# Re-planned pair products in a two-half embedding tower: 48 row steps in place of 56, an earlier function table and lookup ids

### Which function is being tuned?

```python
BATCH, FIELDS, EMB = 512, 32, 64            # 496 pairs of fields, D1 = 256
e = jnp.stack([tbl_f[ids[:, f]] for f in range(32)], axis=1)     # 512 x 32 x 64
rows, cols = np.triu_indices(32, k=1)
p, q = e[:, rows, :], e[:, cols, :]
pij = jnp.einsum('bpe,dpe,bpd->bp', p, kernel, q)   # kernel: 64 x 496 x 64
z = pij @ W.T + b                                   # W: 256 x 496
h = jnp.concatenate([z, dense_ctx], axis=1)         # 512 x 272
h = jnp.maximum(h @ W_top1 + b_top1, 0.0)           # 512
h = jnp.maximum(h @ W_top2 + b_top2, 0.0)           # 256
y = h @ W_top3                                      # 512 x 1, all float32
```

### What was edited?

It changes which blocks go by rows: in the first half 8 blocks (16 row steps) in place of 12 (24 row steps), in the second half 16 blocks (32 row steps) as before, partly others. The first half's row steps are no longer spread at about one for each pair step, but are emitted as soon as their couple's first pair step has been emitted. The first half's rows then fill one chunk of 128 instead of 192 rows in two. VectorE reduces one row step of the first half and seven of the second (before: seven and four), GpSimd none and thirteen (one and fourteen); the rest is ScalarE's, fifteen and twelve (sixteen and fourteen), one quarter per step at most instead of one per 0.8 steps. Couples are transposed one step sooner and may be moved back to a summing up to three steps earlier; the first half's dense layers move to steps with a summing where one is within four steps. In the lookup the ids of the second and third couple are loaded ahead of their tables, ScalarE runs one Square on the identity's first row before its ids are awaited, VectorE zeroes the row sums at the start, and after every two compares it waits for those to be done.

```diff
+LOOKUP_LOADS = ((0, "ids"), (0, "table"), (1, "ids"), (2, "ids"), (1, "table"), (2, "table"))
+COMPARES_AT_ONCE = 2
-ROW_BLOCKS = (((8, 1), (9, 1), (10, 1), (11, 1), (12, 1), (12, 2), (13, 1), (13, 2), (14, 1), (14, 2), (15, 1), (15,
-               2)),
-              ((4, 0), (6, 0), (7, 0), (8, 0), (9, 1), (10, 0), (11, 0), (11, 1), (12, 1), (12, 2), (13, 0), (13, 2),
+ROW_BLOCKS = (((8, 1), (10, 1), (11, 1), (12, 1), (12, 2), (13, 2), (14, 1), (15, 1)),
+              ((4, 0), (6, 0), (7, 0), (8, 1), (9, 1), (10, 0), (11, 0), (11, 1), (12, 0), (12, 1), (13, 1), (13, 2),
                (14, 0), (14, 1), (14, 2), (15, 0)))
-ROW_FROM = (17, 0)
-ROW_RATE = (1.05, 2.55)
+ROW_FROM = (14, 3)
+ROW_RATE = (3.8, 2.0)
-PART_STEPS = 0.8
-DVE_ROWS_AT = ((1, 6, 8, 13, 17, 19, 20), (7, 11, 13, 21))
-POOL_ROWS_AT = ((14,), (0, 3, 4, 5, 9, 15, 17, 18, 20, 22, 24, 26, 28, 30))
-GATHER_LEAD = 20
+PART_STEPS = 1.0
+DVE_ROWS_AT = ((9,), (1, 3, 5, 8, 21, 22, 27))
+POOL_ROWS_AT = ((), (0, 9, 12, 14, 15, 16, 17, 19, 23, 24, 28, 29, 30))
+GATHER_LEAD = 25
-MLP_AT = (15, 22, 27, 40, 44)
+MLP_AT = (1, 14, 35, 42, 45)
-COUPLE_LEAD = 3
+BEHIND = 3
+MLP_SNAP = 4
+COUPLE_LEAD = 4
@@ row_chunks
-    return [(SUM_CHUNKS + c, min(P, ROWS[h] - c * P)) for c in range(-(-ROWS[h] // P))]
+    return [(SUM_CHUNKS + c, P) for c in range(-(-ROWS[h] // P))]
@@ make_plan
-            behind = [k for k in range(at - 2, at + 1) if any(item[0] == "sums" for item in after.get(k, []))]
+            behind = [k for k in range(at - BEHIND, at + 1) if any(item[0] == "sums" for item in after.get(k, []))]
+    for h, mlp_at in layers:
+        done = -1
+        for at, name in mlp_at:
+            behind = [k for k in range(at, at + MLP_SNAP) if k > done and any(
+                item[0] == "sums" for item in after.get(k, []))]
+            done = behind[0] if behind else max(at, done + 1)
+            due(done, *name)
...
@@ sync
-            for c in range(LOOKED_UP):
-                own = slice(0 if c == 0 else lookup_ids(c).start, lookup_ids(c).stop)
-                sp.dma_start(lookup_sb[:, own], lookup_in[:, own]).then_inc(lookup_in_loaded[c], 16)
-                sp.dma_start(tbl[:, c], lookup_tables[c]).then_inc(tables_loaded[c], 16)
+            for c, part in LOOKUP_LOADS:
+                if part == "ids":
+                    own = slice(0 if c == 0 else lookup_ids(c).start, lookup_ids(c).stop)
+                    sp.dma_start(lookup_sb[:, own], lookup_in[:, own]).then_inc(lookup_in_loaded[c], 16)
+                else:
+                    sp.dma_start(tbl[:, c], lookup_tables[c]).then_inc(tables_loaded[c], 16)
@@ scalar
+            act.wait_ge(ident_ready, 1)
+            nc.scalar.activation(y_sb[:, 0:P], ident[0:1, :], ACT.Square).then_inc(table_loaded, 1)
+            act.wait_ge(table_loaded, 1)
@@ vector
+            nc.vector.memset(row_sums[:, :, :], 0.0).then_inc(rows_zeroed, 1)
+            dve.wait_ge(rows_zeroed, 1)
             for m in range(LOOKUP_BY_ACT):
                 dve.wait_ge(lookup_in_loaded[m], 16)
                 for c in range(LOOKUP_BLOCKS):
+                    if c and c % COMPARES_AT_ONCE == 0:
+                        dve.wait_ge(onehot_ready, m * LOOKUP_BLOCKS + c)
                     nc.vector.tensor_scalar(onehot[c][m], lookup_sb[:, lookup_ids(m)], row_of[:, c:c + 1], None,
                                             ALU.is_equal).then_inc(onehot_ready, 1)
```

More of the change, by code:

```diff
@@ L185, in due @@
         after.setdefault(step, []).append(item)
-    last, reduced = HALVES - 1, 0.0
+    last, reduced, layers = HALVES - 1, 0.0, []
     for h in range(HALVES):
@@ L209, in make_plan @@
             late = max(0, rows_due + 1 - base - N_STEPS - MLP_AT[0])
+            mlp_at = []
             for at, name in zip(MLP_AT, names):
[L211 to L215, removed]
+                mlp_at.append((max(base + N_STEPS + at + late, mlp_at[-1][0] + 1 if mlp_at else 0), name))
+            layers.append((h, mlp_at))
     for h in range(HALVES):
@@ L222, in make_plan @@
             at = max(h * N_STEPS + first_steps(h)[c] - lead, at)
-            behind = [k for k in range(at - 2, at + 1) if any(item[0] == "sums" for item in after.get(k, []))]
+            behind = [k for k in range(at - BEHIND, at + 1) if any(item[0] == "sums" for item in after.get(k, []))]
             due(at if near or not behind else behind[-1], "couple", h, c, count)
             c += count
+    for h, mlp_at in layers:
[5 more added lines that the diff above has]
+            due(done, *name)
+            if name[0] == "z_early":
+                due(done, "z_late", h)
+            elif name[0] == "dense":
+                due(done, "h1", *name[1:])
     plan = [("lookup", 0, c) for c in range(LOOKED_UP)]
@@ L399, in build @@
         squared = sem("squared")
+        table_loaded = sem("table_loaded")
         onehot_by_act = sem("onehot_by_act")
@@ L403, in build @@
         ident_ready = sem("ident_ready")
+        rows_zeroed = sem("rows_zeroed")
         sel_ready = sem("sel_ready")
```

### What did one profiled run look like?

The page is one execution under the profiler, slowest core; times in us unless marked ns, Lnnn a source line. Parts: engine busy times, 40 slices in busy tenths (PEclk is TensorE's granted clock), DMA queues, the critical chain, the costliest instruction groups (busy, mean ns, idle before and its releaser), DMA issues.

```text
span 223.3 us, 4614 instructions
## 1 busy us (share of the span) xinstructions
PE 213.1 (95%) x1414; PEld 119.2 (53%) x1414; DVE 170.0 (76%) x165; ACT 145.1 (65%) x1022; POOL 162.3 (73%) x212
## 2 busy tenths in 40 slices
PE   6976899998999999999999999999999999999996
PEld 6742746564455355545664456556462834455583
DVE  2901768879999999999997970969799499998120
ACT  0496110023999999999996951576698487898221
POOL 5877777777777777877777788887878898985000
PEclk9999999999999999999999999999999999999999
DMA  6931617478555546242633524206550603200000
GB/s 181 402 91 24 214 27 237 129 253 272 188 189 151 138 111 206 65 136 66 190 58 104 144 90 117 92 6 131 154 155 16 210 2 106 81 4 0 0 0 0
DMA packets 11305, 26.45 MB, mean 118 GB/s; under 512 B 3153, under 2 KB 3793, under 8 KB 11282
## 3 DMA queue, kind: packets, MB, share of 16 engines
q1 hardware_dynamic: 7570, 22.37, 30.9%
q0 software_dynamic: 3712, 3.81, 8.2%
HBM read 26.16 MB, written 0.00 MB: 117 GB/s over the span
## 4 chain that ended last, share of the span: by engine, by line
PE 72%; POOL 10%; issue 7%; DVE 7%; DMA 2%; ACT 1%; DVEq 0%
PE ps L744 24%; PE ps L737 21%; PE ps L766 13%; POOL emb L489 10%; PE ps L775 4%; DVE prod L617 3%; PE ps L821 3%; PE ps L831 3%; PE ps L709 3%; DVE row_prod L607 2%; DMA emb<-in_tbl,ids_sb 1%; DMA ids_sb<-in_ids 1%; DVE row_sums L623 1%; PE ps L720 1%; DVE dense_w L648 0%
## 5 line engine op out<-in xcount | busy, mean ns | idle before, releaser
L489 POOL DMA_INDIRECT emb<-in_tbl,ids_sb x116 | 113.3, 977 | 35.6 <-issue 33.5
L552 ACT ACTIVATE row_prod<-row_prod 128x64 f32<-128x64 f32 x480 | 114.8, 243 | 14.4 <-DVE row_prod L607 14.3
L617 DVE TENSOR_TENSOR prod<-ps,et 128x1024 f32<-128x1024 f32 x72 | 85.4, 1219 | 34.3 <-PE ps L744 34.1
L552 ACT ACTIVATION_READ_ACCUMULATOR row_prod<-row_prod 128x1 f32 x480 | 90.9, 189 | 0.0
L744 PE MATMUL ps<-et,kw 64*128 64x256 f32 x576 | 74.5, 390 | 1.4 <-ACT et L537 0.7
L744 PEld LDWEIGHTS ps<-et,kw 64*128 64x128 f32 x576 | 53.7, 186 | 27.5 <-issue 24.3
L607 DVE TENSOR_TENSOR row_prod<-ps,emb 128x1024 f32<-128x1024 f32 x56 | 66.4, 1218 | 0.7 <-PE ps L737 0.6
L737 PE MATMUL ps<-kw,et 64*128 64x512 f32 x224 | 58.5, 614 | 1.2 <-DVE row_prod L607 0.8
L506 POOL TENSOR_TENSOR row_prod<-row_prod 128x512 f32<-128x512 f32 (+4 forms) x75 | 45.4, 605 | 4.8
L766 PE MATMUL ps<-prod,sel 128*32 128x512 f32 (+1 forms) x320 | 34.9, 556 | 0.0
L737 PEld LDWEIGHTS ps<-kw,et 64*128 64x128 f32 x224 | 19.6, 185 | 22.6 <-issue 21.8
(11 more groups left out here) (40 smaller groups left out, 70.2 us busy)
## 6 DMA issues: line engine op xcount, KB each, us to landing
kw<-in_k_chunks SPq DMA_DIRECT2D x32, 512.0 KB, 3.6
emb<-in_tbl,ids_sb POOLq DMA_INDIRECT x116, 2.8
emb<-in_lookup_tables SPq DMA_DIRECT2D x3, 512.0 KB, 5.4
w_sb<-in_w_t SPq DMA_DIRECT2D x2, 768.0 KB
w_sb<-in_w SPq DMA_DIRECT2D x2, 512.0 KB
pij<-in_lookup_in SPq DMA_DIRECT2D x2, 256.0 KB, 5.0
pij<-in_lookup_in SPq DMA_DIRECT2D x1, 264.0 KB, 3.0
w1d_raw<-in_w_dense SPq DMA_DIRECT2D x1, 256.0 KB, 4.5
```

Source lines behind the costliest of these rows:

```text
L489: pool.indirect_dma_start(emb[:, bt, (2 * c + x) * D:(2 * c + x + 1) * D], None, tables[f], bass.IndirectOffsetOnAxis(ids_sb[:, f, bt:bt + ...
L552: last = nc.scalar.activation(pairs, pairs, ACT.Copy, accum_out=row_sums[:, h * HBT + STEPS[h][i][4], row:row + 1])
L617: nc.vector.tensor_tensor(prod[:, a % PROD_SLOTS, :, :].rearrange("p j (g b) -> p j g b", b=HB), t.rearrange("p j (g b) -> p j g b", b=HB) ...
```

### How long did it take before?

| | before |
|---|---|
| median of three runs | 224.99 us (224.67 to 226.79) |
| profiled execution | 226.17 us, span in the trace 223.3 us |
| TensorE matmul busy | 213.1 us, 95% |
| VectorE busy | 170.0 us, 76% |
| ScalarE busy | 145.1 us, 65% |
| GpSimd busy | 162.3 us, 73% |
| pair steps, contraction (L744) | 72 steps, 74.5 us busy |
| rows steps, contraction (L737) | 56 steps, 58.5 us busy |
| summing pair steps (L766) | 34.9 us busy |
| granted TensorE clock | 1.00 in every slice |

### What was expected?

The prediction took VectorE to bound the first half (87 us) and TensorE the second. From 225 us it took 5 for VectorE's relief and 0.5 for the lookup: 219.5 us, range 215 to 224.5.

### Faster or slower?

The edit saved 0.65% of the run time.

The changed kernel takes 223.26 us (222.80 to 224.49, 11 runs) against 225.28 us (224.52 to 226.79, 11 runs): ratio 0.9935, 95% interval 0.9914 to 0.9956. By the ratio it is faster by 0.65%, which is 1.5 us; the two medians lie 2.0 us apart. 5.5 us were forecast. The profiled execution took 222.8 us, its span 221.0 us.

What follows compares the result with a forecast made beforehand.

Steps and rivals of the forecast that it cites:

- The lookup is worth 0.5 us, since the gathers do not come sooner.: Lookup: TensorE waits 2.3 us for ScalarE, but soon after 0.5 us for a gathered couple; 0.5 us gain counted.
- The first half is VectorE's: 87 us against 77, so six reductions less are worth 5 of their 7.3 us.: First half: VectorE needs 87 us, TensorE 73 plus some 4 of transposes; bursts not all hidden, so 5 of 7.3 counted.
- Eight more pair steps add 3.7 us to TensorE.: First half: summing 8 more pair steps at 0.46 us adds 3.7 us to TensorE, leaving both engines about 80 to 82.
- The second half sheds about 1 us and absorbs three more reductions.: Second half: TensorE sheds one chunk of row sums, about 1 us; three more reductions, 3.6 us, fall into VectorE's free time.
- The way to the other side that the prediction named: TensorE really full in first half, 3.7 us added, and second-half slots held: about 229 us; slower by over 1%: 0.10.
- the held slots in the second half: Second half: VectorE's three more reductions hold up slots; named with a full TensorE as giving about 229 us.

### Why was the prediction wrong?

The prediction said 219.5 us, range 215 to 224.5 us, almost all of the gain from relieving VectorE in the first half. The direction was right, the reason was not: the kernel takes 223.26 us, and the gain comes from the start. That this lies inside the stated range is luck, since the term that brought the gain was counted at 0.5 us and the new plan, counted at 5 us, brought nothing that could be measured.

**The main cause.** With the changed start alone (the order of the lookup's loads, ScalarE's early Square and VectorE's pauses), on the old plan of steps, the kernel took 222.84 us against 224.91 us (ratio 0.9921, 0.9900 to 0.9942), as fast as the whole change. With the new plan alone it took 225.19 us (ratio 1.0002, 0.9978 to 1.0025). The whole measured gain is in the start. All eight traces show how (us; "to z" is from the first product to the first half's first dense layer):

| kernel | ScalarE's first compare | first product | waits for gathered couples | to z |
|---|---|---|---|---|
| before | 10.01 | 21.62 | 0.5 | 111.47 |
| old plan, pauses alone | 10.10 | 21.72 | 0 | 110.91 |
| old plan, changed start | 7.96 | 19.58 | 0.2 | 111.17 |
| old plan, six short reductions | 10.83 | 22.45 | 0 | 110.26 |
| new plan, old start | 11.09 | 22.71 | 0 | 112.24 |
| changed | 7.36 | 18.99 | 0.9 | 113.31 |
| changed, no pauses | 7.74 | 19.36 | 1.5 | 113.83 |
| changed, 1.84 us of summing left out | 7.52 | 19.14 | 1.0 | 111.47 |

In every one the first product starts 11.6 us after ScalarE's first compare, whatever the gathers did. Less the waits for gathered couples, the stretch to z takes 110.9 to 111.0 us on the old plan and 112.2 to 112.4 us on the new one (leaving aside the two kernels with work cut out).

**"The lookup is worth 0.5 us, since the gathers do not come sooner."** This step failed: in the changed kernel the first product starts 2.63 us sooner. ScalarE's first compare starts 2.65 us sooner, for two reasons. Before, ScalarE's 1.28 us table load stood behind the ids of the third couple:

```profile
8.71 1.28 ACT L523 ACT_TABLE_LOAD   x1 [8.71 <-DMA pij<-in_lookup_in]
10.01 1.33 ACT L523 ACTIVATE row_prod<-pij 128x512 f32<-128x512 int32 x2
```

After, the load is done long before them, and they land 1.35 us sooner (in the traces with the new order of loads at 7.4 to 8.0 us, with the old order at 8.7 to 9.8 us):

```profile
0.73 1.28 ACT L538 ACT_TABLE_LOAD   x1 [0.73 <-PEq L911]
...
7.36 1.34 ACT L545 ACTIVATE row_prod<-pij 128x512 f32<-128x512 int32 x2 [5.02 <-DMA pij<-in_lookup_in]
```

The prediction let a wait of 0.5 us for a gathered couple stop this gain. In the trace that it read the chain of waits does run over the gathers up to that wait, at 32 us, but they were late there because one of them was held. In that trace one early gather took 3.66 us and ended at 7.12 + 3.66 = 10.78 us, while VectorE's sixteen compares ran without a break from 4.24 to 10.67 us (timeline; the last line is from the chain of waits):

```profile
4.24 6.43 DVE L634 TENSOR_SCALAR prod<-pij 128x512 f32<-128x512 int32 x16 [3.07 <-DMA pij<-in_lookup_in]
...
7.12 3.66 POOL L489 DMA_INDIRECT emb<-in_tbl,ids_sb  x1 [0.30 <-issue]
...
13.59 0.94 POOL L489 DMA_INDIRECT emb<-in_tbl,ids_sb  x1 [0.30 <-issue]
...
29.81 2.43 DMA emb<-in_tbl,ids_sb
```

In the changed kernel, with pauses after every two compares, the same gather took 0.98 us, and those that follow it run 2.4 to 2.65 us ahead:

```profile
4.10 7.61 DVE L660 TENSOR_SCALAR prod<-pij 128x512 f32<-128x512 int32 x16 [1.74 <-DMA pij<-in_lookup_in]
...
7.15 0.98 POOL L507 DMA_INDIRECT emb<-in_tbl,ids_sb  x1 [0.30 <-issue]
...
11.21 0.94 POOL L507 DMA_INDIRECT emb<-in_tbl,ids_sb  x1 [0.30 <-issue]
```

But the long hold is in that one trace. In the three other traces with unbroken compares no gather took more than 1.28 us, and on the old start TensorE then did not wait for gathers at all. There the seventh gather starts 8.8 to 8.9 us after the first; in the four traces with pauses 8.0 to 8.4 us after it, in the trace of the kernel before 10.8 us. So the pauses are worth 0.4 to 0.9 us to the gathers where none is held, and 2.4 us or more where one is. The compares themselves got 1.2 us longer (7.61 against 6.43 us), off the path.

The Trainium skill, "SBUF — State Buffer", section "SBUF: two separate sides", says that while VectorE runs an instruction in a mode that uses two ports, GpSimd is locked out of the port pair that they share and cannot write the descriptors of a DMA that it issues, which is then held until VectorE's instruction ends and about 115 ns more. The hold in the trace of before ended 0.11 us after the last compare, which agrees with that figure, but it spanned some nine compares and not one, and the 1.28 us gathers of the other traces did not wait for the last compare. Whether the compares run in such a mode, no run here shows.

Without the pauses the changed kernel took 224.75 us, with a spread of 2.7 us; with the pauses alone the kernel before took 224.69 us (ratio 0.9972). Both parts of the start are needed: the lookup makes the first product sooner, and the pauses keep the gathers from giving the time back. Why some executions without the pauses took longer is open, since they left no trace.

**"The first half is VectorE's: 87 us against 77, so six reductions less are worth 5 of their 7.3 us."** This is the step that cost most. VectorE was priced at 1.22 us a product, the duration of one instruction. Where products follow each other closely, the next starts 1.13 us after the last, before the first has ended:

```profile
93.09 5.75 DVE L639 TENSOR_TENSOR prod<-ps,et 128x1024 f32<-128x1024 f32 x5 [0.90 <-PE ps L770]
```

(5.75 - 1.22) / 4 = 1.13 us. The 64 products and 7 reductions are then 71 x 1.13 = 80 us, 3 us and not 10 us above the 77 us that were summed for TensorE. And those 77 us were too few. A pair step was priced at 0.86 us, but the step behind a summing or a transposition took 1.06 us, also between 120 and 140 us of the kernel before, where VectorE was busy for 11.71 of 20 us (window; chain of waits):

```profile
120.00:140.00 20.00, 20.00 (x124) 10.90 (x118) 11.71 (x11) 10.52 (x77) 16.30 (x20) 1.00 0.38 101
...
128.52 0.59 PE ps L709 x4
129.10 1.06 PE ps L744 x8
130.17 1.85 PE ps L766 x16
132.02 1.06 PE ps L744 x8
```

From 57 to 119 us that chain has seven such steps, by an estimate from these prices 1.4 us more. So the two engines were nearly tied, and ScalarE was full beside them, with 19.45 to 19.81 of each 20 us from 60 to 120 us. With six of VectorE's reductions cut to almost nothing in the kernel before, 1.0 us came off (ratio 0.9958, 0.9946 to 0.9971) instead of 5, and ScalarE's row sums took VectorE's place in the chain. How much ScalarE and how much TensorE held of that stretch was not separated.

**"Eight more pair steps add 3.7 us to TensorE."** The size was right: two groups of 1.90 us more. But the prediction let VectorE's relief cover it. From the first product to the first half's z the changed kernel takes 113.31 us, the kernel before 111.47 us, so the stretch became longer by 1.84 us; 0.4 us of that is the longer wait for a gathered couple, and about 1.4 us is the plan's own. When 1.84 us of summing were left out of the changed kernel, the stretch took 111.47 us. So there TensorE set the pace, time added to it counted, and the relief of the two other engines paid back about 2.4 of the 3.8 us. The way to the other side that the prediction named, TensorE really full in the first half, is what happened there; the held slots in the second half that it named with it did not come.

**"The second half sheds about 1 us and absorbs three more reductions."** This held, and was too small: the first half's z matmuls took 3.65 us instead of 5.30, since its row sums fill one chunk and not two. The 1.65 us came off in full, and from there to the end both kernels take the same (84.9 and 85.05 us) in spite of the three reductions. The prediction named this term and then left it out of its sum. It pays for the 1.4 us that the new plan loses in the first half, which is why the plan alone measured nothing.

**The busy shares could not have told.** TensorE's matmuls were busy for 213.1 us before and 212.9 us after, though the summing took 4.0 us more and z 1.65 us less; its weight loads went from 119.2 to 124.6 us. The Trainium skill, "Perfetto Trace Analysis", section "Identifying the Most-Contended Engine", says that matmul busy time is no good measure of how near TensorE is to its limit, because matmuls are pipelined, and takes the achieved share of peak arithmetic and the weight-load time instead. This trace agrees, as far as the weight loads moved with the work and the matmuls' busy time did not.

### What carries over to other kernels?

Price a stream of instructions by the distance from start to start, and check whether a second engine is full beside the one to be relieved: here VectorE and TensorE were nearly tied and ScalarE was full beside them, so moving work from two of them to the third gained nothing. Where two chains feed the first steps, look for what makes each late, and shorten both: the pauses alone gave 0.6 us here, the changed kernel without them nothing clear of noise, and the whole changed start 2.1 us. Look for the instruction behind which the first step always comes at the same distance; several traces show it at once. A DMA that GpSimd issues is not independent of VectorE: look at its duration beside VectorE's unbroken runs, and in more than one trace, since one long wait may be of one execution only.

### What did the runs show of the hardware that was not expected?

A gather issued by GpSimd beside unbroken VectorE compares mostly took 1.28 us instead of 0.94 us, and in one of four traces one took 3.66 us, up to the end of the compares; with VectorE waiting for its own results after every two compares, the gathers beside them took 0.94 to 1.25 us in four traces. VectorE's products and reductions of 1.22 us each followed one another at 1.13 us from start to start. A pair step on TensorE took 0.86 us behind another contraction, where nothing held it, and 1.06 us behind a summing or a transposition. And a summing group that was cut from 32 matmuls to 4 fell only from 1.90 to 0.98 us. That is 0.033 us for each matmul, so by an estimate from these two groups 0.85 us of a group, nearly half, does not go with the number of its matmuls.
